# A four-stage transformer block on one core: half chunks packed, both ends of a stage rebuilt, and attention values weighed in three rounded products

## The chip, the cores and the metric

The kernel runs on one core of a Trainium2 chip. The metric is the device time of one execution in microseconds (us). Shapes are partitions x elements. PE is TensorE, PEld its weight load, DVE VectorE, ACT ScalarE, POOL GpSimd, SP the engine that issues DMAs.

## What is computed

Sixteen rows-of-tokens x[b] of 128 x 256, with a context of the same shape, go through four layers with a gated residual each:

```python
x = x + tanh(g_xattn[0]) * xattn0(layernorm(x), ctx)        # 16 heads of 8, attends over features
x = x + tanh(g_ffn[0])   * mixture(layernorm(x))            # shared expert + top 2 of 8
x = x + tanh(g_xattn[1]) * xattn1(layernorm(x), ctx)        # 16 heads of 128, 4 kv heads
x = x + tanh(g_ffn[1])   * bitlinear_ffn(layernorm(x))
# mixture: shared = (silu(x @ sh_gate.T) * (x @ sh_up.T)) @ sh_down.T     inner size 704
#          each chosen expert the same with inner size 176, weighed by its share
# xattn1:  q = rms_norm(x @ Wq), k = rms_norm(ctx @ Wk), v = ctx @ Wv, by head of 128
#          probs = softmax(q k.T / sqrt(128)); out = (probs @ v) @ Wo
# bitlinear(x, w) = quantise(rms_norm(x)) @ ternary(w).T; the FFN is
#          bitlinear(silu(bitlinear(x, w_gate)) * bitlinear(x, w_up), w_down), inner size 1024
```

## The kernel before

Each stage is a block of its own with one hand-written instruction stream per engine; between engines stand counting semaphores (`wait(engine, semaphore, count)`), and a stage ends in a barrier of all engines. Nothing is scheduled by a planner: the order in the code is the order on the engine. Names in the profile have a letter ahead of them: m_ is the mixture, c_ the second attention, d_ the bitlinear layer. x is the residual, which stays in SBUF.

**Rounded products.** Where fp32 accuracy is wanted, an operand is split into a part `hi`, rounded to the format fp32r by an ACT copy, and `lo` = value - hi by a DVE subtraction; a product is then the three matmuls hi*hi, lo*hi, hi*lo, accumulated in one PSUM bank.

**Mixture.** The shared expert takes its 704 inner columns in `SHARED_CHUNKS` = 6 chunks of 128, the last one padded with zeros, for four groups of four tiles (512 tokens). PE's order is `up(m+1)`, then `down(m)`. `up` (L837 to L839) projects gate and up of one chunk, 12 matmuls of 128x512; `down` (L857 to L859) adds the chunk to four tiles, three matmuls of 128x256 per tile; two tiles share a bank `acc`, and at a group's first chunk a product of a zero row clears each of the two banks (L853). ACT does silu and the copy `h_hi`, DVE the product and `h_lo`. At a group's end DVE adds the banks to x (L1052), and PE's L853 waits for that. Then come 39 expert row tiles: per tile a transposition (L866), gate and up (L882 to L884), a transposition of the hidden rows (L891), and `row_down` with six matmuls of 128x256 (L902 to L904), three for each half of the 176 = 128 + 48 inner rows, the second half padded with zeros. DVE serves each tile with three instructions (L1057, L1062, L1072).

**Second attention.** Step b of a loop over 16 batches works on batch b (scores, softmax, weighing, output) and on batch a = b + 1 (projections k, v, q0 to q3, their norms, transpositions). Per head group i (four heads, 512 columns) the softmax runs: PE score (L1475); DVE maximum by head (L1654) and subtraction into `probs` (L1657); ACT exponential in place (L1821); DVE sum by head (L1662) and reciprocal (L1664); POOL `norm`, a multiplication (L1953). PE then transposes (L1465), ACT copies to `p_t`, and `weigh` multiplies `v` by `p_t` in plain fp32:

```python
nc.tensor.matmul(pv[:], v_sb[b.parity][:, i, :], p_t[i % 2][:], start=True, stop=True)   # L1485
```

The result is split into `o_hi` (ACT) and `o_lo` (DVE) for `project_out` (L1498 to L1500). A projection's norm is ACT square, DVE sum of squares (L1631), POOL two-step root (L1945, L1948), DVE `scale` (L1643). Ahead of the loop stands a prologue for batch 0, with `WARM` = 8 matmuls of filler (L1558) while nothing else is ready. Behind the loop the last batch has no successor, so no projections lie between its steps.

**Bitlinear.** A prologue on DVE and ACT turns the row statistics of all 16 tiles into quantiser columns (L2151 to L2192); POOL rounds tiles 2 and 3 (`round_x`, L2323 to L2334), and then alternates `inverse_root` (L2342, L2345) with further tiles. DVE's quantisation of the hidden rows of tile 0 waits for `inverse_root(0)`.

## Time and profile before

| what | value |
|---|---|
| median of three runs (lowest, highest) | 1044.88 us (1043.64, 1048.96) |
| the profiled execution, its own time | 1040.57 us |
| its span | 1039.0 us, granted clock 0.971 |
| first attention | 0 to about 287 us |
| mixture, shared expert / expert rows | about 290 to 406 / 406 to 495 us |
| second attention | 496.4 to 945.1 us |
| bitlinear | 945.1 to 1039.0 us |
| busy: PE, DVE, ACT, POOL | 927.2 (89%), 761.2 (73%), 561.5 (54%), 350.3 (34%) us |

Busy is the time in which an engine executed something. PE's 89% is an average over stages; what a removed instruction is worth depends on whether PE is what ends last in that stage, so the stages are read one by one.

### The profile page before, as it was taken

What the parts mean: (1) busy time and instruction counts of PE and PEld (TensorE: products, weight loads), DVE (VectorE), ACT (ScalarE), POOL (GpSimd) and SP (SyncE); (2) the same over time, 40 slices, a digit from 0 to 9 for tenths busy, and PEclk for the clock granted to TensorE, in tenths of its full rate; (3) what the DMA queues carried; (4) which work ended last, traced back from release to release, by engine and by line L of the source; (5) the groups of instructions that cost most, each with busy time, mean ns of one, the idle gap of its engine ahead of it and who ended that gap; (6) DMA issues with size and microseconds to landing.
All of it is one profiled execution on the core that took longest, in us unless ns stands there. A gap on an engine that the chain in (4) does not pass through costs nothing. (4 is left out here: it accounts for less than half of the span.)

```text
span 1039.0 us, 20833 instructions
## 1 busy us (share of the span) xinstructions
PE 927.2 (89%) x6671; PEld 725.1 (70%) x6678; DVE 761.2 (73%) x1443; ACT 561.5 (54%) x1088; POOL 350.3 (34%) x485
## 2 busy tenths in 40 slices
PE   3889999989798889999689999999999999985775
PEld 1555555555787778999568888888888888872554
DVE  5788888883486433555678888888888888775986
ACT  1268888876343323665444555555555555544775
POOL 4102222113117400000544455544445554332771
PEclk9999999999699899999899999999999999998999
DMA  5255555442135220553300000000000000000001
GB/s 172 74 164 171 160 160 159 155 137 77 52 102 168 91 82 26 159 182 124 94 18 17 11 27 25 25 26 25 25 25 26 25 31 0 1 1 1 21 25 36
DMA packets 63212, 75.32 MB, mean 72 GB/s; under 512 B 11155, under 2 KB 52068, under 8 KB 63140
## 3 DMA queue, kind: packets, MB, share of 16 engines
q1 hardware_dynamic: 60068, 66.00, 20.1%
q0 software_dynamic: 3072, 8.39, 2.5%
q8 instruction: 41, 0.67, 0.3%
q14 instruction: 31, 0.25, 0.1%
HBM read 40.35 MB, written 21.10 MB: 59 GB/s over the span
## 5 line engine op out<-in xcount | busy, mean ns | idle before, releaser
L521 ACT ACTIVATE a_probs<-a_p 128x512 f32<-128x512 f32 x256 | 140.0, 595 | 54.3 <-PE a_p L313 52.1
L400 DVE TENSOR_REDUCE a_mx<-a_p 128x4 f32<-128x1024 f32 x128 | 153.2, 1218 | 13.9 <-PE a_p L291 13.8
L313 PE MATMUL a_p<-a_stack 32*128 32x256 f32 x512 | 92.5, 328 | 16.5 <-ACT a_probs L521 13.8
L313 PEld LDWEIGHTS a_p<-a_stack 32*128 32x128 f32 x512 | 60.4, 184 | 62.7 <-ACT a_probs L521 43.6
L1812 ACT ACTIVATE c_sq<-c_pj 128x512 f32<-128x512 f32 x77 | 45.9, 596 | 82.6 <-PE c_pj L1424 81.6
L1498 PE MATMUL c_out<-c_late_hi,c_o_hi 128*128 128x256 f32 x256 | 85.8, 335 | 4.8 <-DVE c_o_lo L1669 3.6
L1974 POOL DMA_INDIRECT c_gathered<-results_dram,index x32 | 34.3, 1073 | 153.6 <-DVE c_wqk L1750 146.0
L1948 POOL TENSOR_TENSOR c_rms<-c_ms,c_half_neg 128x4 f32<-128x4 f32 x80 | 81.1, 1013 | 12.2 <-POOL c_ms L1945 0.6
L1953 POOL TENSOR_TENSOR c_probs<-c_probs,c_inv 128x512 f32<-128x512 f32 x64 | 66.3, 1036 | 37.9 <-DVE c_inv L1664 37.9
L291 PE MATMUL a_p<-a_stack 31*128 31x256 f32 x512 | 67.4, 347 | 7.0 <-DVE a_mx L400 4.1
L1500 PE MATMUL c_out<-c_late_hi,c_o_lo 128*128 128x256 f32 x256 | 72.3, 282 | 0.0
L1499 PE MATMUL c_out<-c_late_lo,c_o_hi 128*128 128x256 f32 x256 | 72.2, 282 | 0.0
L1631 DVE TENSOR_REDUCE c_ssq<-c_sq 128x4 f32<-128x512 f32 x80 | 54.4, 680 | 23.7 <-ACT c_sq L1812 23.7
L1945 POOL TENSOR_SCALAR c_ms<-c_ssq 128x4 f32<-128x4 f32 x80 | 16.6, 208 | 160.1 <-DVE c_ssq L1631 159.9
L326 PE MATMUL a_pv<-a_probs,a_vst 128*32 128x256 f32 x1024 | 69.0, 387 | 0.5 <-ACT a_probs L521 0.5
L1475 PE MATMUL c_sc<-c_k_t,c_q_t 128*128 128x128 f32 x496 | 66.1, 277 | 0.0
L1485 PE MATMUL c_pv<-c_p_t,c_v 128*128 128x512 f32 x128 | 65.5, 593 | 0.7 <-issue 0.7
L1475 PEld LDWEIGHTS c_sc<-c_k_t,c_q_t 128*128 128x128 f32 x496 | 62.1, 194 | 1.3
L1801 ACT ACTIVATE c_p_t<-c_tr 128x512 f32<-128x512 f32 x64 | 38.2, 597 | 44.1 <-PE c_tr L1465 44.1
L1801 ACT ACTIVATE c_o_hi<-c_pv 128x512 fp32r<-128x512 f32 x64 | 38.2, 597 | 39.3 <-PE c_pv L1485 39.3
L1498 PEld LDWEIGHTS c_out<-c_late_hi,c_o_hi 128*128 128x128 f32 x256 | 48.6, 190 | 14.0 <-issue 7.2
L1422 PE MATMUL c_pj<-early_hi,c_in_hi 128*128 128x512 f32 x124 | 54.2, 437 | 3.0 <-DVE c_kn L1643 1.4
(375 smaller groups left out, 2675.4 us busy)
## 6 DMA issues: line engine op xcount, KB each, us to landing
a_stack<-a_split SPq DMA_DIRECT2D x48, 256.0 KB
stage<-in_mix_w_dram SPq DMA_DIRECT2D x19, 384.0 KB, 3.2
stage<-in_att_w_dram SPq DMA_DIRECT2D x10, 512.0 KB, 4.2
rows_dram<-a_zeros SPq DMA_DIRECT2D x13, 384.0 KB, 3.6
two_xn<-rows_dram SPq DMA_DIRECT2D x39, 128.0 KB, 2.5
results_dram<-kept_row_y SPq DMA_DIRECT2D x39, 128.0 KB, 1.7
a_bit_f<-in_bit_w_dram SPq DMA_DIRECT2D x12, 256.0 KB, 3.1
c_bits<-in_bit_w_dram SPq DMA_DIRECT2D x12, 256.0 KB, 2.8
```

What stands on the lines that cost most here:

```text
L291: last = nc.tensor.matmul(p1[pair][:, (2 * i + tc) * D:(2 * i + tc + 1) * D], stacks[n % SLOTS][rows, g, 0, tc * P:(tc + 1) * P], stacks[n ...
L313: last = nc.tensor.matmul(p2[k % 2][:, c * D:(c + 1) * D], stacks[n % SLOTS][rows, g, 1, c * P:(c + 1) * P], stacks[n % SLOTS][rows, g, 0, ...
L326: last = nc.tensor.matmul(pv[32 * j:32 * j + 32, u * D:(u + 1) * D], vst[n % 2][:, c, at:at + 32], probs[g % 2][:, j, c, :], start=q == 0 ...
L400: nc.vector.tensor_reduce(out, p1[pair][:].rearrange("p (i c s) -> p i c s", i=2, c=2), AX.X, ALU.max, negate=True).then_inc(s["max_done"], 1)
L521: nc.scalar.activation(probs[g % 2][:, j, :, :].rearrange("p c t -> p (c t)"), p2[k % 2][:], ACT.Exp).then_inc(s["exp_done"], 1)
L1475: last = nc.tensor.matmul(sc_of(b, i)[:, h * P:(h + 1) * P], q_t[b.parity][:, i, h * P:(h + 1) * P], k_t[b.parity][:, i, :], start=True, s ...
L1498: nc.tensor.matmul(out[:, 0:D], oh, wh, start=i == 0 and h == 0, stop=False)
L1499: nc.tensor.matmul(out[:, 0:D], oh, wl, start=False, stop=False)
L1500: last = nc.tensor.matmul(out[:, 0:D], ol, wh, start=False, stop=i == 3 and h == 3)
L1801: return nc.scalar.activation(dst, src, ACT.Copy)
L1948: nc.gpsimd.tensor_tensor(rms[:, cols], ms[:, cols], half_neg[:], ALU.pow).then_inc(s["rms_done"], 1)
L1953: nc.gpsimd.tensor_tensor(heads(probs[i][:]), heads(probs[i][:]), spread(inv[:, 4 * i:4 * i + 4]), ALU.mult).then_inc(s["norm_done"], 1)
```

## The change

Nothing of the first attention changes. In the other stages:

- **Shared expert.** Of 704 columns the last 64 now make a half chunk whose single projection holds 64 gate and 64 up rows. ACT's silu writes them 64 partitions up, DVE multiplies there, ACT copies twice, DVE's low part is written in place of one copy, so `down` takes two matmuls per tile instead of three. The zero-row matmuls go: the first matmul on a bank has `start`.
- **Expert rows.** The 48-row half holds its rows twice (hi and lo), so `row_down` takes five matmuls; DVE's product and low part become two instructions each.
- **Second attention, loop.** `weigh` is a rounded product: `v` and `p_t` become hi and lo, with a new DVE subtraction for each (`values_low`, `weights_low`). DVE's subtraction of the maximum and its sum by head go: ACT's exponential reads PSUM, one instruction per head, with the negated maximum as bias and the sum as its accumulated output. PE's score of group 1 moves ahead of the last output projection; DVE, ACT and POOL have new orders.
- **Its two ends.** `WARM` is 18; the scores of groups 0 and 1 of batch 0 and a projection of batch 1 stand among the last transpositions of the prologue; one combination of expert rows moves from the prologue into step 0. The last batch uses four banks for `pv`. Row statistics of 13 tiles are turned into quantiser columns during the last step, on POOL (two powers of 13 columns) and DVE.
- **Bitlinear.** DVE and ACT keep only the statistics of tile 15; POOL rounds tiles 2 and 3, then does a chain of 13 instructions for the three remaining columns (`late_columns`), and only then `inverse_root(0)`.

```diff
-                if j == 0:
-                    for bank in acc:
-                        nc.tensor.matmul(bank[:], zero_row[:], w_hi[0:1, 0:TOK], start=True, stop=False)
...
+                    nc.tensor.matmul(out, hi, w_hi[:, col:col + D], start=j == 0 and t % 2 == 0, stop=False)
+                    last = nc.tensor.matmul(out, hi, w_lo[:, col:col + D], start=False, stop=is_half(m) and t % 2 == 1)
+                    if not is_half(m):
+                        last = nc.tensor.matmul(out, lo, w_hi[:, col:col + D], start=False, stop=False)
...
+                    last = nc.tensor.matmul(out, hi, wl, start=False, stop=kc == 1)
+                    if kc == 0:
+                        nc.tensor.matmul(out, lo, wh, start=False, stop=False)
...
+                if m >= 2 and is_half(m - 2):
+                    wait(pe, s["mul_done"], m - 1)
...
-WARM = 8
+WARM = 18
...
-                nc.tensor.matmul(pv[:], v_sb[b.parity][:, i, :], p_t[i % 2][:], start=True, stop=True).then_inc(s["pv_ready"], 1)
+                nc.tensor.matmul(pv_of(b, i)[:], vh, p_hi[i % 2][:], start=True, stop=False)
+                nc.tensor.matmul(pv_of(b, i)[:], vl, p_hi[i % 2][:], start=False, stop=False)
+                nc.tensor.matmul(pv_of(b, i)[:], vh, p_lo[i % 2][:], start=False, stop=True).then_inc(s["pv_ready"], 1)
...
-                nc.vector.tensor_tensor(heads(probs[i][:]), heads(sc_of(b, i)[:]), spread(top[:, 4 * i:4 * i + 4]),
...
-                nc.scalar.activation(probs[i][:], probs[i][:], ACT.Exp).then_inc(s["exp_done"], 1)
+                wait(act, s["max_done"], 4 * b.number + i + 1)
+                wait(act, s["pt_tr"], 4 * (b.number - 1) + i + 1)
+                for h in range(HPK):
+                    cols, at = slice(h * P, (h + 1) * P), slice(4 * i + h, 4 * i + h + 1)
+                    last = nc.scalar.activation(probs[i][:, cols], sc_of(b, i)[:, cols], ACT.Exp, bias=top[:, at], accum_out=tot[:, at])
+                last.then_inc(s["exp_done"], 1)
...
+            def weights_low(b, i):
+                wait(dve, s["pt_read"], 4 * b.number + i + 1)
+                nc.vector.tensor_tensor(p_lo[i % 2][:], pt_of(b, i)[:], p_hi[i % 2][:].bitcast(F32), ALU.subtract).then_inc(s["p_lo"], 1)
...
-            pool.wait_ge(s["set_done"], 7)
-            pool.wait_ge(s["rq_done"], 1)
-            for n in range(DVE_ROUNDS, AHEAD):
+            for n in range(FIRST_ROWS, AHEAD):
                 round_x(fixed(n))
+            late_columns()
             paired_loop(pool, 0, B - AHEAD, step)
```

On PE in a steady step of the second attention, around the weighing of head group 0, before:

```order
L1424 MATMUL c_pj<-early_hi,c_in_lo 128x512
L1485 MATMUL c_pv<-c_p_t,c_v 128x512
L1465 MATMUL c_tr<-ident,c_probs 128x128 x4
L1445 MATMUL c_tr<-ident,c_qn 128x128 x4
L1422 MATMUL c_pj<-kept_x_hi,c_in_hi 128x512
```

and in the changed kernel:

```order
L1450 MATMUL c_pj<-early_hi,c_in_lo 128x512
L1513 MATMUL c_pv<-c_p_hi,c_v_hi 128x512
L1514 MATMUL c_pv<-c_p_hi,c_v_lo 128x512
L1515 MATMUL c_pv<-c_p_lo,c_v_hi 128x512
L1491 MATMUL c_tr<-ident,c_probs 128x128 x4
L1471 MATMUL c_tr<-ident,c_qn 128x128 x4
```

One fp32 matmul, which the chip runs as two records, has become three of the rounded kind; the last of them reads the low part that DVE makes. On DVE from the start of the step of batch 1, before (c_kn is the scaled k, c_ssq the sum of squares of a projection):

```order
L1654 TENSOR_REDUCE c_top<-c_sc 128x4
L1657 TENSOR_TENSOR c_probs<-c_sc,c_top 128x512
L1631 TENSOR_REDUCE c_ssq<-c_sq 128x4
L1662 TENSOR_REDUCE c_tot<-c_probs 128x4
L1664 RECIPROCAL c_inv<-c_tot 128x4
L1643 TENSOR_TENSOR c_kn<-c_pj,c_rms 128x512
```

and in the changed kernel:

```order
L1695 TENSOR_REDUCE c_top<-c_sc 128x4
L1672 TENSOR_REDUCE c_ssq<-c_sq 128x4
L1695 TENSOR_REDUCE c_top<-c_sc 128x4
L1700 RECIPROCAL c_inv<-c_tot 128x4
L1684 TENSOR_TENSOR c_kn<-c_pj,c_rms 128x512
L1700 RECIPROCAL c_inv<-c_tot 128x4
L1718 SCALAR_TENSOR_TENSOR x<-c_out,gates,x 128x256
L1704 TENSOR_TENSOR c_v_lo<-c_pj,c_v_hi 128x512
L1672 TENSOR_REDUCE c_ssq<-c_sq 128x4
L1709 TENSOR_TENSOR c_p_lo<-c_tr,c_p_hi 128x512
```

Subtraction and sum have left DVE; the low parts of `v` and of `p` have come, and the maxima of two groups stand early. On POOL where the bitlinear stage begins, before:

```order
L2323 TENSOR_TENSOR d_xs<-x,d_mean 128x256
L2327 TENSOR_TENSOR d_xs<-d_xs,d_amax 128x256
L2331 TENSOR_TENSOR d_xs<-d_xs,d_magic 128x256
L2334 TENSOR_TENSOR d_xq<-d_xs,d_magic 128x256
L69 UNCONDITIONAL_BRANCH
L69 ISA
L2342 TENSOR_SCALAR d_hms<-d_ssq 128x1
L2345 TENSOR_TENSOR d_hr<-d_hms,d_half_neg 128x1
```

and in the changed kernel (the chain behind the rounding of tile 3; after it come L2459, L2460 and then the root of tile 0):

```order
L2418 TENSOR_TENSOR d_xq<-d_xs,rows_magic 128x256
L2448 TENSOR_SCALAR rows_rstd<-rows_mv 128x3
L2449 TENSOR_TENSOR rows_rstd<-rows_rstd,rows_half_neg 128x3
L2450 TENSOR_TENSOR rows_rms<-rows_rstd 128x3
L2451 TENSOR_TENSOR rows_rms<-rows_rms,rows_mv 128x3
L2452 TENSOR_SCALAR rows_rms<-rows_rms 128x3
L2453 TENSOR_TENSOR rows_rms<-rows_rms,rows_half_neg 128x3
L2454 TENSOR_TENSOR rows_rms<-rows_rms,rows_rstd 128x3
L2455 TENSOR_TENSOR rows_amax<-rows_amax,rows_rms 128x3
L2456 TENSOR_SCALAR rows_unit<-rows_amax 128x3
L2457 TENSOR_TENSOR rows_amax<-rows_unit,rows_minus_one 128x3
L2458 TENSOR_TENSOR rows_amax<-rows_amax,rows_rms 128x3
```

Between the rounding of tile 3 and the root of tile 0 there now stands that chain.

## Rows read from the trace of the kernel before

**Rows 1.** Stages in windows: each engine's busy us, PE's clock, DMA share, GB/s.
```profile
290.00:406.00 116.00, 106.55 (x571) 91.67 (x570) 60.51 (x116) 39.02 (x65) 35.28 (x32) 0.94 0.30 99
406.00:494.00 88.00, 87.03 (x633) 83.41 (x632) 50.32 (x130) 53.62 (x160) 0.00 (x0) 1.00 0.46 145
538.72:907.67 368.95, 363.51 (x2298) 305.01 (x2296) 306.99 (x579) 196.17 (x346) 176.96 (x247) 1.00 0.07 20
```

**Rows 2.** Timeline of PE in the shared expert: start, duration, instruction.
```profile
302.88 0.39 PE L839 MATMUL m_u<-m_x_lo,early_hi 128*128 128x512 f32 x1
303.12 0.28 PE L857 MATMUL m_acc<-early_hi,kept_h_hi 128*128 128x256 f32 x1
303.24 0.28 PE L858 MATMUL m_acc<-early_lo,kept_h_hi 128*128 128x256 f32 x1
```

**Rows 3.** Waits of PE, shared expert (285 to 410): total us, times, longest.
```profile
PE m_acc L853 <- DVE x L1052: 9.3, 3, 3.1
```

**Rows 4.** Timeline of PE at one group's start in the shared expert.
```profile
354.89 1.03 PE L853 MATMUL m_acc<-early_hi,m_zero_row 1*128 1x512 f32 x2 [3.12 <-DVE x L1052]
```

**Rows 5.** Groups by line, expert rows: count, busy us, mean ns, idle before.
```profile
L1057 DVE TENSOR_TENSOR m_x_lo<-m_misc,m_x_hi 128x256 fp32r<-128x256 f32 x39 | 16.5, 422 | 22.1 <-ACT m_x_hi L1143 22.1
...
L1062 DVE TENSOR_TENSOR two_xn<-two_xn,m_g 128x176 f32<-128x176 f32 x39 | 13.0, 333 | 14.5 <-ACT two_xn L1178 14.5
```

**Rows 6.** Timeline of PE in the prologue of the second attention.
```profile
507.62 0.44 PE L1396 MATMUL c_tr<-ident,c_xn 128*128 128x128 f32 x2 [3.30 <-DVE c_xn L1599]
...
510.07 0.63 PE L1424 MATMUL c_pj<-early_hi,c_in_lo 128*128 128x512 f32 x1
...
530.81 0.50 PE L1422 MATMUL c_pj<-early_hi,c_in_hi 128*128 128x512 f32 x1 [1.39 <-DVE c_kn L1643]
```

**Rows 7.** Timeline of PE in a steady step: weighing, then the next instruction.
```profile
892.38 1.02 PE L1485 MATMUL c_pv<-c_p_t,c_v 128*128 128x512 f32 x2
893.24 0.60 PE L1445 MATMUL c_tr<-ident,c_qn 128*128 128x128 f32 x4
```

**Rows 8.** Groups by line, steady steps (540 to 905): DVE's removed kinds and a low part.
```profile
L1657 DVE TENSOR_TENSOR c_probs<-c_sc,c_top 128x512 f32<-128x512 f32 x55 | 38.0, 691 | 3.3
L1669 DVE TENSOR_TENSOR c_o_lo<-c_pv,c_o_hi 128x512 fp32r<-128x512 f32 x55 | 37.5, 682 | 0.6 <-ACT c_o_hi L1801 0.2
L1662 DVE TENSOR_REDUCE c_tot<-c_probs 128x4 f32<-128x512 f32 x55 | 37.5, 681 | 4.2 <-ACT c_probs L1821 2.5
```

**Rows 9.** Timeline of ACT: back-to-back instructions of 256 and 512 columns, and an accumulator read.
```profile
411.63 0.38 ACT L1143 ACTIVATE m_x_hi<-m_u 128x256 fp32r<-128x256 f32 x1
411.91 0.38 ACT L1143 ACTIVATE m_x_hi<-m_misc 128x256 fp32r<-128x256 f32 x1
...
880.33 0.62 ACT L1821 ACTIVATE c_probs<-c_probs 128x512 f32<-128x512 f32 x1
880.85 0.81 ACT L1846 ACTIVATE c_bits<-c_bits,c_magic,bit_scale 128x512 f32<-128x512 f32 x1
...
957.40 0.19 ACT L2273 ACTIVATION_READ_ACCUMULATOR d_sq<-d_h 128x1 f32 x1
957.50 1.24 ACT L2267 ACTIVATE d_sg<-d_g,d_gate_a 128x512 f32<-128x512 f32 x2
```

**Rows 10.** Timeline, last batch's first scores to the bitlinear's first root (PE, POOL, DVE).
```profile
911.42 1.01 POOL L1948 TENSOR_TENSOR c_rms<-c_ms,c_half_neg 128x4 f32<-128x4 f32 x1
...
919.43 0.83 PE L1475 MATMUL c_sc<-c_k_t,c_q_t 128*128 128x128 f32 x6
...
945.11 0.06 DVE L2143 MEMSET d_eps<- 128x1 f32 x1 [0.34 <-PEq L1354]
...
951.72 0.61 POOL L2323 TENSOR_TENSOR d_xs<-x,d_mean 128x256 f32<-128x256 f32 x1 [20.46 <-DVE d_xq L2190]
...
957.76 0.19 POOL L2342 TENSOR_SCALAR d_hms<-d_ssq 128x1 f32<-128x1 f32 x1
958.09 0.56 POOL L2345 TENSOR_TENSOR d_hr<-d_hms,d_half_neg 128x1 f32<-128x1 f32 x1
```

More of the change, by code:

```diff
@@ L1501, in project_out, with step @@
                 last.then_inc(s["out_ready"], 1)
-            def step(b, do_b=True, do_a=True, do_x=True, before=True):
+            def step(b, do_a=True, do_x=True, do_b=True, before=True, begun=False, next_scores=False):
                 a = b.plus(1)
-                if do_b:
+                if not begun:
                     score(b, 0)
-                if do_a:
+                if do_a and not begun:
                     project(a, 0)
+                if not begun:
+                    score(b, 1)
                 if do_b and before:
@@ L1567, in _ @@
             transpose_in(fixed(1))
-            for i in range(1, 4):
-                transpose_q(first, i)
-            step(fixed(0), before=False)
+            transpose_q(first, 1)
+            score(first, 0)
+            transpose_q(first, 2)
+            project(fixed(1), 0)
+            score(first, 1)
+            transpose_q(first, 3)
+            step(fixed(0), before=False, begun=True)
             step(fixed(1))
             paired_loop(pe, 2, B - 2, step)
-            step(fixed(B - 2), do_x=False)
+            step(fixed(B - 2), do_x=False, next_scores=True)
             b = fixed(B - 1)
-            score(b, 0)
             score(b, 1)
@@ L1681, in row_statistics, with aggregate, chain, ranges @@
                     nc.vector.tensor_reduce(extreme[:, bass.ds(b.number, 1)], xres[:, b.number, :], AX.X, op)
+            def aggregate():
+                for b in range(READY_ROWS):
+                    last = nc.vector.bn_aggr(rows["mv"][:, b, :], stats[:, b, :])
+                last.then_inc(s["aggr_done"], 1)
+            def chain(instruction):
+                instruction.then_inc(s["row_chain"], 1)
+                dve.wait_ge(s["row_chain"], next(steps))
+            def ranges():
+                dve.wait_ge(s["aggr_done"], 1)
+                mean, up, down = rows["mv"][:, done, 0], rows["amax"][:, done], rows["unit"][:, done]
+                chain(nc.vector.tensor_copy(rows["mean"][:, done], mean))
+                chain(nc.vector.tensor_tensor(up, shared["row_max"][:, done], mean, ALU.subtract))
+                chain(nc.vector.tensor_tensor(down, mean, shared["row_min"][:, done], ALU.subtract))
+                nc.vector.tensor_tensor(up, up, down, ALU.max).then_inc(s["range_done"], 1)
@@ L1683, in clamp_bits, with first_rows @@
+            def first_rows(b):
+                part = qn[b][:, 0:D]
+                chain(nc.vector.tensor_scalar(part, xres[:, b, :], rows["mean"][:, b:b + 1], rows["amax"][:, b:b + 1],
+                                              ALU.subtract, ALU.mult))
+                nc.vector.tensor_scalar(rows["first_xq"][:, b, :], part, ROUND, ROUND, ALU.add, ALU.subtract)
             def clamp_bits(b):
@@ L1739, in step @@
                     split_in(b.plus(2))
-                if do_b:
+                if not drain:
                     split_out(b, 3)
@@ new lines, in _ @@
+            for n in range(READY_ROWS, B):
+                last = nc.vector.bn_aggr(mv[:, n, :], stats[:, n, :])
+            last.then_inc(s["stats_done"], 1)
+            dve.wait_ge(s["stats_done"], 2)
+            tt = nc.vector.tensor_tensor
+            nc.vector.tensor_copy(mean[:, late], mv[:, late, 0])
+            tt(amax[:, late], shared["row_max"][:, late], mv[:, late, 0], ALU.subtract)
+            tt(unit[:, late], mv[:, late, 0], shared["row_min"][:, late], ALU.subtract).then_inc(s["x_chain"], 1)
@@ L2431, in halves @@
         return w.reshape(w.shape[0], 2, P).transpose(2, 1, 0)
-    rows = SHARED_CHUNKS * P
+    whole, half = sh_gate.shape[0] // P, P // 2
     out = np.zeros((P, CHUNKS * PIECE_COLS), np.float32)
```

484 lines of the change are left out of this document (272 added, 212 removed).

## The prediction

> **What bounds the kernel now.** I read the stages in windows first [rows 1], since the page's 89% for PE is an average, and then, stage by stage, the waits of PE and the timeline where it waits. In the shared expert PE is busy 106.55 of 116.00 us, and the waits name one gap: three stalls, 9.3 us together, at the start of a group, where PE waits for DVE to add the last group to x [rows 3]. In the expert rows PE is busy 87.03 of 88.00 us. In the steady stretch of the second attention, from the k transpositions of step 0 to those of step 14, it is busy 363.51 of 368.95 us: 26.35 us per batch (368.95 / 14), 25.96 busy and 0.39 idle. So in these three stretches a matmul taken out of PE's stream is worth its whole spacing as long as DVE and ACT keep up; DVE is at 307 of 369 us in the loop, ACT at 196. At both ends of the second attention and at the start of the bitlinear layer PE waits instead (the gaps in [rows 6], and 25.7 us from the last batch's first scores to the barrier [rows 10]); there the chain of latencies counts, not the matmuls. The first attention is untouched.
>
> **Shared expert: -9.5 us.** Neighbouring projections start 0.24 us apart and neighbouring `down` matmuls 0.12 apart [rows 2]. The half chunk drops 6 projections and 4 `down` matmuls per group: 6 x 0.235 + 4 x 0.12 = 1.9, times 4 groups = 7.5. The zero-row pair took 1.03 us behind a stall [rows 4]; three such pairs are about 2.9, of which some comes back if the matmuls that then come first behind the stall run as slowly; with the first group's pair at full speed I take 2.0. The stall itself stays, because the last `down` and DVE's addition follow each other as before, and what lies between them on PE is one whole `up`. The new wait of PE for the product two chunks back has one chunk of PE's work, 12 projections and 12 `down` matmuls or 4.2 us, as its cover; without the cover it would cost ACT's and DVE's two instructions, about 1.2 us per group. ACT's second copy and DVE's half-height operations lie beside PE, which is busy where they run. Bounds -8 (zero rows only 0.5) to -11 (2.9, and part of the stalls).
>
> **Expert rows: -4.2 us.** One of six `down` matmuls goes per tile: 39 x 0.12 = 4.7. In exchange DVE gets two more instructions per tile. Its three instructions take 0.42 + 0.33 + 0.42 us, and before two of them it waits for ACT 36.6 us in all, 0.94 per tile [rows 5]; an extra instruction of some 0.18 us each fits, but it stands in the chain PE, ACT, DVE, PE, and every fourth tile DVE also splits weights. I take 0.5 off. Bounds 0 (the chain becomes late by as much as PE gains) to -4.7.
>
> **Prologue of the second attention: -4.5 us.** The trace shows PE idle 3.30 us before the first transpositions, then projections that take 0.63 us where others take 0.39 [rows 2], and 1.39 us waiting for the scaled k at 530.81 [rows 6]. Ten more filler matmuls end before 507.62, so they cost nothing, and keep PE active to within a microsecond of its first real work. Following the new order by hand with the trace's durations, the first two scores and the first projection of batch 1 now fill the waits for the scaled q, and the projection that starts at 530.81 starts at about 526. What limits it there is DVE's scaled k, which now stands behind the early combination of expert rows (an estimate of 1.8 us: four DVE instructions of some 0.42 each [rows 5]). Bounds -3 to -6.
>
> **Loop: -9 us.** PE: a weighing takes 0.86 us from its start to the next instruction [rows 7]; three rounded matmuls of 512 columns take 3 x 0.235 = 0.70 [rows 2]. That is 0.16 x 4 = 0.64 per batch, and 25.96 becomes about 25.3. DVE: four subtractions of 0.69 and four sums of 0.68 go, five low parts of 0.68 come [rows 8]: 2.1 us less per batch, so DVE has room. ACT: a 512-column exponential starts 0.52 us before its successor, and 256 columns take 0.28 [rows 9], so 128 columns are some 0.16; an accumulator read is followed 0.10 later and lasts 0.19. Four of each are 4 x 0.26 = 1.05 if they overlap as these rows do, and 4 x (0.27 + 0.19) = 1.84 if each ends before the next. No row shows four in turn; I take 1.3, nearer to the rows that overlap. ACT's 14 us per batch become 17 of about 26: no bound, but the latency counts. Hand replay of a steady step: PE's transposition of group 2 needs the low part of group 1, which comes 12.1 us plus one group of exponentials after the step's first score, while PE is free at 13.3; so it waits when that group takes over 1.2 us, here 0.1. Weighing of group 2 waits 0.2 for the split of group 1's output, which on ACT now stands behind an exponential and a copy, and the projection of the next k waits 0.1 for DVE's split of the normalised x. With 0.4 of waits the period is 25.7: -0.65 x 14 = -9. Bounds: 0 (waits eat it all) to -14.7 (no waits, 25.3).
> The Trainium skill, page "ScalarE: Activation LUTs", section "Rules for kernel authors", speaks against the split: it gives about 0.3 us per ACTIVATE plus 0.83 ns per element, so that four of 128 columns would be, as an estimate from that page, 1.62 us where one of 512 is 0.73. The trace has 0.52 for the latter [rows 9], so the measurement is the lower; by the page's figure the period would be 26.0 and the loop's gain some 5 us.
>
> **End of the second attention and start of the bitlinear layer: -2.7 us.** Count from the last batch's first scores, 919.43. The barrier is passed 25.7 us later, and the root that lets tile 0 go on ends at 958.65, 39.2 later [rows 10]. New: row statistics of tile 15 (three DVE instructions of about 0.42, by the same shape in [rows 5]) move behind the barrier, and the reordered drain gives about 0.5: the barrier at 23.9. POOL's two powers of 13 columns stand between its `norm`s there; a power took 1.01 for 4 columns and 0.56 for one [rows 10], 0.15 per column, so each is 2.4 us, and the replay has PE work under it. Behind the barrier POOL starts at once and rounds tiles 2 and 3 in 6.0 us (951.72 to 957.76). Then, ahead of the root of tile 0, comes the new chain: three powers of three columns at 0.86 and ten small ones at 0.33 [rows 10], 5.9 us. The root ends at 23.9 + 6.0 + 5.9 + 0.2 + 0.9 = 36.9, 2.3 earlier than now, though the first product would be ready far sooner: most of what the shorter DVE and ACT prologue saves goes into POOL's queue. DVE's quantisation of tile 0 waits there, and PE behind it. With a little for tiles that are further on by then I take -2.7. Bounds: 0 to -6, the latter if the pieces of POOL's chain overlap.
>
> **Sum.** -9.5 - 4.2 - 4.5 - 9 - 2.7 = -29.9. On the profiled execution, 1040.57 us with a span of 1039.0 and 1.57 around it, that is 1010.7. The median of the three runs, 1044.88, is 4.3 above that execution; on it the forecast is 1015.0.
>
> **Rivals.** (1) Slower: the loop becomes bound by the chain from the maximum over four exponentials, `norm`, transposition, copy and low part, which PE now waits for before the next transposition and the third rounded matmul. For it speaks that the chain got one DVE instruction and three ACT instructions longer; against it that the replay finds 1.2 us of room and only one group of four on the path. The rest gains 20.9, so the loop must lose 20.9 / 14 = 1.5 per batch: a period of 27.85, 2.5 us of waits, reached when a group of exponentials takes 3.7 us, twice my upper bound. At 4.2 us the period would be 28.3 and the total 1044.9 - 20.9 + 28 = 1052. (2) The loop gains nothing: the same chain, with a group near 1.84 us or with waits on DVE that the replay misses; period 26.3, total 1024. The page's figure above stands between this and the forecast, at 1019. (3) The expert rows keep their tile time, since DVE's extra instructions lengthen the chain, so that the change does not do there what it says: +4.2, total 1019; with (2) and no gain at the bitlinear start (POOL's chain longer than 8 us) 1031. (4) The replay's waits are absent and the bitlinear start gains its 6: 1015 - 5.7 - 3.3 = 1006.
>
> **How the numbers follow.** About 0.5% (5 us) is what a measurement of this kernel can tell from no change. Chances: the forecast within some 5 us 0.42, rival 4 and beyond 0.17, rival 2 or 3 alone 0.20, both together 0.10, gains that nearly cancel 0.05, rival 1 0.06. Range: the sum of the low ends is -11 - 4.7 - 6 - 14.7 - 6 = -42 (1002.5), that of the high ends -11 (1034); all ends at once are unlikely, yet the terms share causes, so I keep 1002 to 1033. Faster 0.89, same 0.05, slower 0.06.
>
> **What would show it right or wrong.** Right: no zero-row group left and the stalls at group starts still about 3 us; an expert row tile 0.11 us shorter; two k transpositions 25.7 us apart in the loop, with PE waiting for `p_lo` by tenths; an exponential group of 1.1 to 1.5 us; the root of tile 0 about 37 us after the last batch's first scores, behind POOL's chain. Wrong: PE's waits in the loop over 1 us per batch, DVE named before the gate product of the expert rows, or the last batch's barrier no earlier than 25 us after its first scores.

## The result, and the profile after

The changed kernel takes 1039.93 us (median of 20 runs, 1035.88 to 1050.78) where the kernel before takes 1044.72 (20 runs, 1043.50 to 1055.43): a ratio of 0.9946, 95% interval 0.9922 to 0.9969. It is faster by 4.8 us where 29.9 were forecast, and 1039.9 lies above the range of 1002 to 1033.

The two profiled executions are closer to each other than the medians: 1040.57 us before, 1040.69 after (spans 1039.0 and 1038.4). The execution profiled before was faster than any of its 20 timed runs, so some 4 us between profiles and medians can't be put on a stage. The table goes by the two profiles. Its stages are cut at PE's instructions: first `up`, first row transposition, first transposition of x, the k transpositions of steps 0 and 14, and the end of the first root in the bitlinear layer.

| stage | before | after | difference | forecast |
|---|---|---|---|---|
| shared expert | 122.94 | 114.78 | -8.2 | -9.5 |
| expert rows | 90.28 | 92.04 | +1.8 | -4.2 |
| prologue | 42.26 | 38.49 | -3.8 | -4.5 |
| loop, 14 batches | 368.95 (26.35 each) | 374.32 (26.74) | +5.4 | -9 |
| last batch to first root | 50.98 | 52.75 | +1.8 | -2.3 |
| from the first root to the end | 80.35 | 82.86 | +2.5 | -0.4 |

Two stages gained most of what was forecast, and the four others, forecast to gain 16, lost 11.5. The same view as [rows 1], cut at these marks except that the first line starts at 285.00 (each engine's busy us with its count, PE's granted clock, DMA share, GB/s):

```profile
285.00:397.94 112.94, 101.98 (x545) 88.93 (x544) 66.07 (x129) 45.75 (x74) 33.47 (x32) 0.92 0.32 102
397.94:489.98 92.04, 87.16 (x595) 79.05 (x594) 61.32 (x206) 54.54 (x162) 0.00 (x0) 1.00 0.45 141
489.98:528.47 38.49, 32.91 (x152) 26.23 (x152) 26.72 (x52) 20.94 (x51) 23.44 (x31) 0.87 0.23 69
528.47:902.79 374.32, 361.44 (x2353) 312.27 (x2352) 281.96 (x541) 242.44 (x739) 176.06 (x247) 1.00 0.07 20
902.79:955.54 52.75, 38.49 (x234) 31.38 (x235) 28.29 (x82) 26.01 (x75) 25.52 (x44) 0.89 0.00 1
```

In the expert rows PE is idle 4.9 us where it was idle 2.2 over the whole stage; in the loop 12.9 (0.92 per batch) where it was idle 5.4. DVE has less to do in the loop, 282 us for 307, and still PE waits for it. The waits of PE name the operands (engine, tile and line <- releaser: us in total, times, longest); first the loop, 529 to 902:

```profile
PE c_pj L1448 <- DVE c_in_lo L1666: 4.2, 12, 0.4
PE c_pv L1513 <- DVE c_o_lo L1714: 3.8, 14, 0.3
PE c_tr L1461 <- DVE c_p_lo L1709: 3.6, 13, 0.4
```

Each falls once in nearly every batch, and each is a low part. What one costs is more than its idle time: neighbouring projections last 0.40 us and start 0.235 apart, so they overlap, and behind a wait that overlap is lost. The cost is therefore read from starts. The timeline of PE in the step from 689.04 to 715.86, around its four waits (start, duration, instruction):

```profile
694.59 0.40 PE L1450 MATMUL c_pj<-kept_h_hi,c_in_lo 128*128 128x512 f32 x1
695.26 0.47 PE L1513 MATMUL c_pv<-c_p_hi,c_v_hi 128*128 128x512 f32 x1 [0.27 <-DVE c_o_lo L1714]
...
701.34 1.06 PE L1501 MATMUL c_sc<-c_k_t,c_q_t 128*128 128x128 f32 x8
702.76 0.49 PE L1448 MATMUL c_pj<-early_hi,c_in_hi 128*128 128x512 f32 x1 [0.37 <-DVE c_in_lo L1666]
...
707.72 0.39 PE L1450 MATMUL c_pj<-early_hi,c_in_lo 128*128 128x512 f32 x1
708.18 0.50 PE L1448 MATMUL c_pj<-early_hi,c_in_hi 128*128 128x512 f32 x1
...
715.25 0.40 PE L1450 MATMUL c_pj<-kept_h_hi,c_in_lo 128*128 128x512 f32 x1
715.86 0.66 PE L1461 MATMUL c_tr<-ident,c_kn 128*128 128x128 f32 x4 [0.21 <-DVE c_p_lo L1709]
```

A projection is followed 0.235 us later when nothing holds PE, and a score of eight some 0.81 later. So 695.26 is 0.43 late, 702.76 is 0.61, 708.18 is 0.23 and 715.86 is 0.38: 1.6 us in a step of 26.82. Without them the step is 25.2; the forecast gave PE 25.3.

### The profile page after: what moved, and what is told of

It is laid out like the page before. It is cut to its first block and busy times, and to the rows that moved or that the text cites. A ratio compares the mean times of both kernels' runs of the same rounds, so it can differ in the third digit from the quotient of the medians.

```text
span 1038.4 us, 21273 instructions
## 1 busy us (share of the span) xinstructions
PE 921.7 (89%) x6658; PEld 729.4 (70%) x6665; DVE 740.1 (71%) x1468; ACT 616.4 (59%) x1538; POOL 359.5 (35%) x506
## 5 line engine op out<-in xcount | busy, mean ns | idle before, releaser
L1921 ACT ACTIVATE c_probs<-c_sc,c_top 128x128 f32<-128x128 f32 x248 | 87.9, 369 | 43.7 <-DVE c_top L1695 43.5
L2049 POOL TENSOR_TENSOR c_rms<-c_ms,c_half_neg 128x4 f32<-128x4 f32 x80 | 81.1, 1014 | 12.2 <-POOL c_ms L2046 0.6
L1528 PE MATMUL c_out<-c_late_hi,c_o_hi 128*128 128x256 f32 x256 | 75.8, 296 | 1.6 <-DVE c_o_lo L1714 1.6
L1709 DVE TENSOR_TENSOR c_p_lo<-c_tr,c_p_hi 128x512 fp32r<-128x512 f32 x64 | 43.7, 682 | 25.9 <-ACT c_p_hi L1898 25.9
L1448 PE MATMUL c_pj<-early_hi,c_in_hi 128*128 128x512 f32 x120 | 51.6, 430 | 7.1 <-DVE c_in_lo L1666 4.2
L1898 ACT ACTIVATE c_p_hi<-c_tr 128x512 fp32r<-128x512 f32 x64 | 38.7, 604 | 27.2 <-PE c_tr L1491 27.2
L1695 DVE TENSOR_REDUCE c_top<-c_sc 128x4 f32<-128x512 f32 x62 | 42.4, 684 | 16.1 <-PE c_sc L1501 16.1
```

Source lines behind the costliest of these rows:

```text
L1528: nc.tensor.matmul(out[:, 0:D], oh, wh, start=i == 0 and h == 0, stop=False)
L1921: last = nc.scalar.activation(probs[i][:, cols], sc_of(b, i)[:, cols], ACT.Exp, bias=top[:, at], accum_out=tot[:, at])
L2049: nc.gpsimd.tensor_tensor(rms[:, cols], ms[:, cols], half_neg[:], ALU.pow).then_inc(s["rms_done"], 1)
```

## The experiments

All are the changed kernel with one edit, the last two with several, and are timed against the kernel before on the same chip. The edits are shown with shortened names and without the lines between. Stage times are from their profiles, cut as in the table.

### The changed kernel once more

> The changed kernel itself, on the chip and in the call of the next three, so that their stages can be set beside it. By stage as in its first profile: 92.0 us from the first expert row transposition to the first transposition of the second attention, 38.5 in the prologue, 26.75 per batch in the loop (14 batches, 374 us), 39.6 from the k transpositions of step 14 to the barrier, 96 in the bitlinear stage, each within 0.5 us; ratio 0.992 to 0.997. If a stage moves by more than 1 us from one profile to the next, what is read from one profile is worth less than that.

1041.41 us (10 runs), ratio 0.9956 (0.9933 to 0.9978). Expert rows 92.01, loop 374.20 (26.73 per batch), last batch to first root 52.57: within 0.2 of the table. The prologue took 37.48, the shared expert 113.82, and the part from the first root to the end 85.86. Over all profiles of kernels that have the changed kernel's code there, the shared expert took 110.7 to 116.3 us and the last part, but for the runs that spread POOL's chain, 81.4 to 85.9. So the +2.5 of the table's last line is smaller than this spread and its size is not shown, though all these values lie above the 80.35 of the one profile before; and the shared expert's -8.2 is one value between -6.7 and -12.2. The loop and the rows hardly vary: with the changed code for the stage, the loop took 374.1 to 374.4 us and the rows 91.6 to 92.0.

### The loop: weighing in plain fp32 again

```diff
-  nc.tensor.matmul(pv, v_hi, p_hi, start=True, stop=False)
-  nc.tensor.matmul(pv, v_lo, p_hi, start=False, stop=False)
-  nc.tensor.matmul(pv, v_hi, p_lo, start=False, stop=True)
+  nc.tensor.matmul(pv, v_sb[b.parity][:, i, :], p_t[i % 2][:], start=True, stop=True)
```

and without DVE's `values_low` and `weights_low`; the four exponentials and all else stay.

> Only the weighing of the second attention is as before, one plain fp32 matmul: no low parts of the values and the probabilities. The exponentials by head on PSUM and the new orders stay. Theory (the loop lost its gain to PE's waits for low parts that DVE and ACT make too late, about 1.6 us per batch): PE's sum rises by 0.64 per batch to 25.9, the wait of the k transposition for the low part goes, and DVE has 3.4 us less to do per batch, so that the waits at the first projection and the third weighing shrink: 26.2 per batch, the loop 7 us shorter than in the changed kernel. Rival (the four exponentials with their accumulator reads, 1.38 us a group, are what delays): the period stays at 26.8 or rises to 27.4 with PE's sum.

1023.02 us, ratio 0.9767 (0.9725 to 0.9808). The loop took 366.12 us, 26.15 per batch, and the last batch up to the bitlinear layer's first transposition 33.49 where the changed kernel takes 39.6. So the three rounded products cost 0.59 per batch and 6 us at the end, though they save PE some 0.4 us per batch: a weighing takes 0.76 us in the mean of the changed kernel's loop (0.69 to 0.79), where the plain one takes 0.86 [rows 7]. Of the three waits one is left, and it is short (waits of PE, 530 to 890):

```profile
PE c_pv L1512 <- DVE c_o_lo L1702: 2.3, 14, 0.2
```

### The loop: the softmax of before, with rounded weighing

```diff
+  DVE: tensor_tensor(probs[i], sc, spread(top), subtract)    # behind the maximum
-  ACT: four activation(Exp, bias=top, accum_out=tot) from PSUM
+  ACT: activation(probs[i], probs[i], Exp)
+  DVE: tensor_reduce(tot, probs[i], add)                     # ahead of the reciprocal
```

> Only the softmax of the second attention is as before: DVE subtracts the maximum and sums by head, ACT has one exponential per group. The rounded weighing and the new orders stay. Theory (DVE's and ACT's late low parts delay PE): DVE gets 5.5 us more per batch, some 25.6 of the period, and stands ahead of the low parts more often: 27.5 per batch or more, the loop at least 10 us longer. Rival (the exponentials delay): with 0.52 us a group again the period falls to 26.2 or less, the loop 8 us shorter.

1072.3 us, ratio 1.0246 (1.0211 to 1.0281): slower than both. The loop took 401.31, 28.67 per batch. With the rounded products kept, splitting the exponentials was therefore not the loss; without it, with eight more DVE instructions per batch, the low parts come later still (waits of PE, 530 to 890; the first was 3.6):

```profile
PE c_tr L1461 <- DVE c_p_lo L1714: 10.9, 12, 0.9
PE c_pj L1448 <- DVE c_kn L1684: 6.7, 12, 0.6
```

### The loop: only the order on DVE and ACT

The first of three moves DVE's `combine(b + 3)` behind the two splits that PE waits for at a step's end:

```diff
-  if do_x and do_c: combine(b.plus(3))
   if do_x: split_in(b.plus(2))
   if not drain: split_out(b, 3)
+  if do_x and do_c: combine(b.plus(3))
```

> The changed kernel with one swap on DVE in the loop: the combination of expert rows (two additions, mean and variance, 1.9 us from first to last) stands behind the low part of the normalised x and the last output's low part, not ahead of them. Theory (PE's waits are DVE instructions that stand behind others): the wait at the first projection of a step, 0.57 us, goes and the period falls from 26.74 to 26.2, the loop 374.3 to 367. Rival (the four waits are one chain, and what is taken from one comes back at the next): the period stays above 26.6.

1036.76 us, ratio 0.9915 (0.9887 to 0.9944); loop 372.80, 26.63 per batch. The wait for `c_in_lo` went, and one for the scaled k came (`c_kn`, 6.9 us, 13 times): the rival's outcome.

The second also moves the copies and low parts ahead of squares and sums that are not yet needed:

```diff
 ACT:
+  evacuate_p(b, 1); split_out(b, 0)    # were behind square(a, 2)
   square(a, 2)
+  split_out(b, 1)                      # was behind evacuate_p(b, 2)
   exp(b, 3)
 DVE:
+  weights_low(b, 1)                    # was behind total(b, 2)
   total(b, 2); split_out(b, 0)
+  sum_squares(a, 2)                    # was ahead of total(b, 2)
+  split_out(b, 1)                      # was behind weights_low(b, 2)
   scale(a, 2); sum_squares(a, 3); weights_low(b, 2)
```

> The swap of the run before, and the orders around the low parts: ACT copies the probabilities and the output ahead of the squares of the next projection and ahead of the last group's exponentials, DVE makes the low part of the probabilities ahead of the reciprocal and the sums of squares. Theory: three of the four waits (0.38, 0.44, 0.57 us per batch) go or shrink to 0.4 together: period 25.7, loop 360, 14 us less than in the changed kernel. Rival (the chain through the exponentials and the low part is too long whatever the order): above 26.4.

1031.48 us, ratio 0.9857 (0.9829 to 0.9885); loop 364.96, 26.07 per batch, between the two theories. The same instructions in another order gave back 0.67 of the 1.04 by which the period had missed the forecast. No low part is waited for any more (waits of PE, 530 to 890):

```profile
PE c_pj L1448 <- DVE c_kn L1684: 7.0, 13, 0.9
PE c_tr L1471 <- DVE c_qn L1684: 2.7, 12, 0.2
```

The third keeps these orders and puts `combine` between the first maximum and the first sum of squares of a step, so that it no longer stands ahead of the next step's maxima.

> The loop with the orders of the run before it (copies and low parts ahead), and the combination of expert rows moved once more: from the end of a step, where it now delays the scaled k of the next step by its 1.9 us, to the gap in which DVE waits for the first square of a step (1.44 us idle). Theory (PE's sum is 25.2 per batch, what is above it is order): the wait for the scaled k, 7.0 us in 13 steps, goes: 25.5 per batch, the loop 357 to 359. Rival (the wait comes back at the next low part): above 26.0.

1027.18 us, ratio 0.9814 (0.9791 to 0.9837); loop 363.71, 25.98 per batch, mostly the rival's outcome. The wait for `c_kn` fell only to 5.9 us in 13 times. It ends the chain from a batch's first projection through ACT's square, DVE's sum, POOL's root and DVE's `scale`. Whether it yields to yet another order was not tried.

### The expert rows: six `down` matmuls and three DVE instructions again

```diff
-  last = nc.tensor.matmul(out, hi, wl, start=False, stop=kc == 1)
-  if kc == 0:
-      nc.tensor.matmul(out, lo, wh, start=False, stop=False)
+  nc.tensor.matmul(out, hi, wl, start=False, stop=False)
+  last = nc.tensor.matmul(out, lo, wh, start=False, stop=kc == 1)
```

and on DVE one product of 128x176 and one subtraction of 128x256 instead of two of each.

> The expert rows as before: six down matmuls per tile, and one DVE instruction each for the product and the low part. Theory (DVE's two more instructions per tile, 0.20 and 0.29 us, stand in the chain of a tile and behind every fourth tile's weight split): the stage gets shorter though PE gets 0.12 us more per tile: tiles of 2.20 us instead of 2.26, the stage 90.3 instead of 92.0. Rival (PE's work sets the tile, and the first profile's tiles were slow by chance): 39 x 0.12 = 4.7 us longer, 96.7.

1038.06 us, ratio 0.9911 (0.9877 to 0.9945); the rows took 90.49 us, 1.55 less than the changed kernel's 92.04 with one matmul more per tile; the two later runs with the old rows took 90.19 and 89.89. The waits of PE before the gate product, first in the changed kernel (400 to 488):

```profile
PE m_g L884 <- DVE m_x_lo L1067: 2.5, 7, 0.6
```

and in this one:

```profile
PE m_g L884 <- DVE m_x_lo L1066: 0.6, 1, 0.6
```

DVE's groups by line in the changed kernel's rows, which answer to [rows 5] (shapes, count, busy us, mean ns, idle before):

```profile
L1067 DVE TENSOR_TENSOR m_x_lo<-m_misc,m_x_hi 128x256 fp32r<-128x256 f32 x39 | 16.6, 424 | 11.5 <-ACT m_x_hi L1155 11.1
L1072 DVE TENSOR_TENSOR two_xn<-two_xn,m_g 128x176 f32<-128x176 f32 x39 | 13.0, 334 | 15.8 <-ACT two_xn L1195 15.6
L1085 DVE TENSOR_TENSOR m_x_hi<-m_u,m_x_hi 64x128 fp32r<-64x128 f32 x39 | 11.5, 294 | 0.5
L1083 DVE TENSOR_TENSOR m_x_lo<-m_u,m_x_hi 128x128 fp32r<-128x128 f32 x39 | 11.1, 284 | 0.4 <-ACT m_x_hi L1155 0.4
L1073 DVE TENSOR_TENSOR two_xn<-two_xn,m_g 128x48 f32<-128x48 f32 x39 | 7.7, 198 | 0.0
L1078 DVE TENSOR_TENSOR early_lo<-stage,early_hi 128x1024 fp32r<-128x1024 f32 x4 | 4.9, 1226 | 0.1
```

Two subtractions of 0.28 and 0.29 us took the place of one of 0.42, and 48 columns of product cost 0.20: 0.36 more per tile for DVE, and from the tenth tile on every fourth one 1.23 for a weight split besides (six in all; four have the name shown). DVE's idle ahead of `m_x_lo` fell from 22.1 us to 11.5, and in the tiles with a split PE waited: the six took 2.57 us in the mean, the tile behind each 2.27, and the next two 2.17 and 2.13, where a tile took 2.20 in the mean before and 2.09 was forecast.

The 1.5 us didn't reach the end. The prologue took 39.74 where the changed kernel run again took 37.48, so the two stages together took 130.2 here and 129.5 there. PE's timeline at the first transposition of that stage and at the first one of x, for the changed kernel run again:

```profile
490.69 0.41 PE L1422 MATMUL c_tr<-ident,kept_ctx 128*128 128x128 f32 x2 [1.21 <-PEq L742]
...
501.69 0.44 PE L1422 MATMUL c_tr<-ident,c_xn 128*128 128x128 f32 x2 [0.90 <-DVE c_xn L1640]
```

and with the old rows:

```profile
488.96 0.41 PE L1418 MATMUL c_tr<-ident,kept_ctx 128*128 128x128 f32 x2 [1.21 <-PEq L742]
...
500.75 0.44 PE L1418 MATMUL c_tr<-ident,c_xn 128*128 128x128 f32 x2 [3.28 <-DVE c_xn L1636]
```

The x of batch 0 waits for the gather of the expert rows: it came 11.0 us behind the stage's start in the one and 11.8 in the other, so 0.8 of the gain was gone there, and the rest within the prologue. The median is 3.3 us below the changed kernel's, but the intervals overlap, and the stages don't show where a gain would lie.

### The last batch: plain weighing there alone

```diff
+  if b.is_number(B - 1):
+      nc.tensor.matmul(pv, stage[0][:, i * HD1:(i + 1) * HD1], sq[i % 2][:], start=True, stop=True)
+      return
```

`values_low` and `weights_low` are left out there too; the loop keeps the three products.

> The changed kernel with plain fp32 weighing in the last batch alone; the loop stays as in the changed kernel. Theory (in the last batch nothing lies beside the chain, and each low part of the probabilities and of the values adds a DVE instruction of 0.69 us to it, and queues behind others): from the k transpositions of step 14 to the first transposition of the bitlinear stage 34 us instead of 39.5, as in the run with plain weighing everywhere; loop 374. Rival (that run gained there because its loop handed over earlier): 38 or more.

1032.4 us, ratio 0.9871 (0.9846 to 0.9897). The loop is unchanged (374.21), and the last batch, up to the bitlinear layer's first transposition, took 33.55 us where the changed kernel took 39.6. PE's timeline in the changed kernel shows a low part's share, and another one:

```profile
912.06 1.06 PE L1501 MATMUL c_sc<-c_k_t,c_q_t 128*128 128x128 f32 x8
...
923.38 0.55 PE L1513 MATMUL c_pv<-c_p_hi,c_v_hi 128*128 128x512 f32 x1 [2.10 <-issue]
923.73 0.63 PE L1514 MATMUL c_pv<-c_p_hi,c_v_lo 128*128 128x512 f32 x1
...
927.17 0.80 PE L1513 MATMUL c_sc<-c_p_hi,c_v_hi 128*128 128x512 f32 x1 [1.53 <-DVE c_p_lo L1709]
...
929.04 0.41 PE L1530 MATMUL c_out<-c_late_hi,c_o_lo 128*128 128x256 f32 x1
929.26 0.41 PE L1528 MATMUL c_out<-c_late_hi,c_o_hi 128*128 128x256 f32 x1
```

The waits are 2.10 and 1.53 us; with the plain product the same two are 1.38 and 0.69, shorter by 0.72 and 0.84, each about the 0.68 of a low part. Behind 934 two more of 0.71 and 0.98 face one of 0.55, which makes 2.7 us of waits in all. The rest is slow matmuls: from the first wait to 930.3, and again from 937.3 to 940.6, those of the output projection start 0.21 apart where others of that shape are 0.12 apart. Twenty-four do, which is 24 x 0.09 = 2.2 us, and the six of the two weighings in the first stretch add, as an estimate from their starts, some 1.1. That accounts for the 6 us. The windows of the last batch, first the changed kernel's behind the first wait, then its two slow stretches:

```profile
923.00:942.40 19.40, 14.86 (x73) 12.55 (x73) 9.46 (x31) 6.96 (x17) 3.23 (x6) 0.74 0.00 1
...
923.38:930.33 6.95, 5.42 (x19) 4.35 (x20) 2.65 (x6) 3.08 (x11) 2.84 (x5) 0.52 0.00 0
...
937.26:940.65 3.39, 3.39 (x18) 3.39 (x17) 1.42 (x4) 0.85 (x2) 0.00 (x0) 0.50 0.00 0
```

and the plain one's:

```profile
921.00:935.18 14.18, 11.51 (x69) 8.37 (x70) 6.72 (x26) 7.35 (x18) 4.02 (x7) 1.00 0.01 1
```

The granted clock is 0.74 behind the wait in the one, 0.52 and 0.50 in its slow stretches, and 1.00 in the other. So more of the 6 us is the clock than the waits.

### The last batch: POOL's and DVE's order

The chain of 13 columns moves behind the last `norm` on POOL, and on DVE `total(b, 0)` moves forward and the quantisers move behind the last split.

> Only in the last attention batch: POOL's chain for 13 columns (two powers of 2.42 us) stands behind the last normalisation instead of between them, DVE takes the first reciprocal ahead of the last output split of the batch before, and its quantiser columns behind the last output's low part. Theory (the powers and the order delay the normalisations): from the k transpositions of step 14 to the first transposition of the bitlinear stage 37.0 instead of 39.5 us. Rival (the low parts of the probabilities, which PE waits for 1.5 to 2.1 us each there, set the end): 39 or more; that the run with plain weighing took 33.5 there speaks for this.

1038.92 us, ratio 0.9924 (0.9901 to 0.9946). Last batch 37.98: 1.5 us better than the changed kernel run again (39.43), somewhat over half of what was expected and 1 short of the rival's bound. The other runs with the changed kernel's last batch took 38.56 to 39.70 there, so only 0.6 of it is clear of their spread. The low parts still stand in every chain, and the clock behind 926 was 0.81.

### The bitlinear start: POOL's chain in pieces

```diff
-  late_columns()                       # 13 operations in a row, ahead of step 0
-  paired_loop(pool, 0, B - AHEAD, step)
+  pieces = late_columns()              # as a generator, one operation each
+  for n in range(8):
+      step(fixed(n))
+      for _ in range(2): next(pieces, None)
+  paired_loop(pool, 8, B - AHEAD, step)
```

DVE and ACT wait for the chain's end at tile 12 instead of tile 4.

> Only in the bitlinear stage: POOL's 13 instructions for the last three columns are spread, two behind each of its steps 0 to 6, so that the root of tile 0 comes right behind the rounding of tile 3. Theory (the chain is what holds tile 0 and 6 us of PE): the root ends 7.2 us behind the first transposition of the stage instead of 13.1, and the stage ends 3 to 5 us earlier, since POOL has 0.3 to 1.2 us of room per tile in the steady part. Rival (POOL's queue is the bound of the early tiles wherever the chain stands): the end moves by less than 1 us.

1034.72 us, ratio 0.9889 (0.9868 to 0.9910), 6.7 us below the changed kernel run again. POOL's timeline in the changed kernel, from the 13-column powers over its first instruction behind the barrier to the first root:

```profile
912.92 2.42 POOL L2116 TENSOR_TENSOR rows_rstd<-rows_rstd,c_half_neg 128x13 f32<-128x13 f32 x1
...
942.38 0.61 POOL L2407 TENSOR_TENSOR d_xs<-x,rows_mean 128x256 f32<-128x256 f32 x1 [13.40 <-POOLq L1377]
...
948.38 0.19 POOL L2448 TENSOR_SCALAR rows_rstd<-rows_mv 128x3 f32<-128x3 f32 x1
...
954.64 0.19 POOL L2426 TENSOR_SCALAR d_hms<-d_ssq 128x1 f32<-128x1 f32 x1
954.98 0.56 POOL L2429 TENSOR_TENSOR d_hr<-d_hms,rows_half_neg 128x1 f32<-128x1 f32 x1
```

and with the chain in pieces:

```profile
946.29 0.61 POOL L2422 TENSOR_TENSOR d_xq<-d_xs,rows_magic 128x256 bf16<-128x256 f32 x1
946.99 0.19 POOL L2430 TENSOR_SCALAR d_hms<-d_ssq 128x1 f32<-128x1 f32 x1
947.33 0.56 POOL L2433 TENSOR_TENSOR d_hr<-d_hms,rows_half_neg 128x1 f32<-128x1 f32 x1
```

The chain is 6.3 us long (948.38 to 954.64). In pieces, the root ends 6.9 us behind the layer's first transposition instead of 13.1. From the last batch to the root the stage took 46.58 us, and the rest 82.61, within its spread: nothing shows that any of the 6 us was given back, and the median keeps them all, where 3 to 5 were expected.

### All together, rounded and plain

Rounded: the old expert rows, the third loop order, the plain last batch and the chain in pieces. Plain: the plain weighing everywhere, the old expert rows and the chain in pieces.

> Everything together, with the rounded weighing kept in the loop: expert rows as before, the loop's orders with the early combination, plain weighing in the last batch, POOL's chain for the last columns spread. If the stages add: rows 90.4, loop 358, 34 to the bitlinear stage, its end 6 us earlier at most: 1040 - 1.5 - 16 - 5.5 - 5 = 1012 us, ratio 0.968. If what is taken out comes back elsewhere: 1022 or more.

> The plain weighing everywhere, with the expert rows as before and POOL's chain for the last columns spread: 1022.4 - 1.5 - 5 = 1016 us, ratio 0.970; loop 366, 33.5 to the bitlinear stage. It tells whether the rounded weighing, once its orders are right, is worth anything: the rounded one should be 4 to 8 us faster in the loop.

Rounded 1017.23 us, ratio 0.972 (0.9697 to 0.9743); plain 1019.18, ratio 0.9726 (0.9693 to 0.9758). Both beat both kernels, and the timing can't tell them apart; 1012 and 1016 were expected if all gains added. In the rounded one the rows took 90.19 us, the loop 363.91 (25.99 per batch), the last batch to the first root 40.25; the second window is its last batch behind 910:

```profile
526.60:890.51 363.91, 354.77 (x2354) 313.59 (x2352) 278.14 (x540) 240.81 (x739) 175.47 (x247) 1.00 0.07 21
...
910.00:923.89 13.89, 11.52 (x69) 8.38 (x70) 6.61 (x25) 7.05 (x18) 3.73 (x7) 1.00 0.00 1
```

The loop and the end add: against the changed kernel run again, -10.3 in the loop and -12.3 from the last batch to the root make -22.6 of the 24.2 by which the medians differ. The old rows again add nothing: -1.8 in their stage, +2.9 in the prologue. The plain loop takes 26.15 per batch, 0.16 more than the rounded one here, 2.2 us in 14 where 4 to 8 were expected. This does not price the products alone: the plain loop keeps the changed kernel's order and the rounded one has the rewritten order, and no run has a plain loop in the rewritten order. In the same order, that of the changed kernel, the rounded products lose 0.59.

## Why the prediction was wrong, step by step

**What held.** The shared expert gained 8.2 us of 9.5, with its stalls where they were: 9.3 us in three before [rows 3], 10.2 in three after. The prologue gained 3.8 of 4.5. In the loop PE's own sum came to 25.2, in the step read above, where 25.3 was forecast; that is partly luck, since a weighing took 0.76 us and not 0.70, and so saved some 0.4 per batch and not 0.64. The group of four exponentials, which no row of before showed, came to 1.38 us where 1.3 was assumed, with the reads overlapping. ACT's timeline of one group, its last read and what follows it (712.43 to 713.81):

```profile
712.43 0.37 ACT L1921 ACTIVATE c_probs<-c_sc,c_top 128x128 f32<-128x128 f32 x1 [1.43 <-DVE c_top L1695]
712.69 0.19 ACT L1921 ACTIVATION_READ_ACCUMULATOR c_probs<-c_sc,c_top 128x1 f32 x1
...
713.72 0.21 ACT L1921 ACTIVATION_READ_ACCUMULATOR c_probs<-c_sc,c_top 128x1 f32 x1
713.81 0.61 ACT L1909 ACTIVATE c_sq<-c_pj 128x512 f32<-128x512 f32 x1
```

By the price per ACTIVATE and per element in the Trainium skill, page "ScalarE: Activation LUTs", section "Rules for kernel authors", the estimate for it was 1.62, which spoke against the split; the measured 1.38 is lower. The run with the old softmax, 2.46% slower than before, decides for the split where the rounded products are kept. POOL's prices held too: 2.42 us for 13 columns (2.4 forecast) and 6.3 for the chain (5.9).

**The loop, the largest miss: -9 forecast, +5.4 measured.** The step that failed is "with 0.4 of waits the period is 25.7". The waits were 1.6 us. The replay knew all three low parts and found 0.1, 0.2 and 0.1 us where the rows show 0.38, 0.43 and 0.61, with a fourth stall of 0.23. It took too little for what stands ahead of each low part on its engine. The second and third reorderings show this cause: with the same instructions, 26.74 became 26.07 and 25.98. The first alone moved the wait to another operand and gave 0.1. The plain weighing shows the price: 26.15 without the two kinds of low part. So rival (2), the loop gains nothing, came true and went beyond its 26.3; rival (1) did not, the group of exponentials being 1.38 and not 3.7. What is left when the order is rewritten, 0.3 over the forecast period and 0.7 over the forecast sum of PE, goes with the waits for `c_kn` and `c_qn`; their cause is open.

**The expert rows: -4.2 forecast, +1.8 measured.** "I take 0.5 off" for DVE's extra instructions failed, with its bound of 0. Rival (3) named the mechanism, and the run with six matmuls shows it: with one matmul more and two DVE instructions fewer the stage is 1.55 us shorter. An extra instruction was put at 0.18 us; the split of the subtraction cost 0.16 and the extra product 0.20, so the prices held. What was wrong was the room: the 0.94 us per tile that DVE spent waiting for ACT is a mean over tiles, and every fourth tile has a split of 1.23 us in it, whose delay reaches into the tile behind it. The forecast had a second fault that this miss hides: in the runs with the old rows a shorter stage was given back in the prologue, in part where x waits for the gather.

**The end: -2.7 forecast, +4.3 measured, of which 2.5 may be the spread of unchanged code.** The step that failed is the replay of the last batch, "the barrier at 23.9", 1.8 us earlier than before. POOL's first instruction behind the barrier starts at 942.38, 30.3 us behind the last batch's first scores at 912.06. Those scores now stand earlier in the step, so it is better read from the k transpositions of step 14: the barrier came 39.6 us behind them, where before it came 37.4, so 2.2 later. The replay went with the reordering and left out that each group's low part stands in a chain without cover, where the loop's is partly hidden, and that the granted clock falls there. The run with a plain last batch shows the size, 6 us, of which 2.7 are waits and some 3.3 the clock; the two orders on POOL and DVE were worth 0.6 to 1.5. From the barrier to the root it took 13.2 us where 13.0 was forecast, so POOL's chain cost what was forecast; that it could be spread at no cost elsewhere was not seen.

**The range.** The terms were taken as sharing causes, and they did, but in one direction: in the loop, the expert rows and the last batch an extra instruction on DVE stood behind others in a fixed order. Rivals 2 and 3 together, with no gain at the bitlinear start, gave 1031; a loop, rows and an end that got worse were in no bound of their terms. "Gains that nearly cancel", which is what came, had a chance of 0.05. All three signs of being wrong came: PE's waits cost 1.6 us per batch (0.92 of it idle), DVE stood ahead of the gate product, and the barrier came 30.3 us behind the first scores.

## What to carry to other kernels

Splitting an operand in two to save matmul time puts one more instruction into the chain that feeds the matmul, so the gain is the matmul time minus what that instruction waits behind on its engine; rewrite that engine's order together with the product, or leave the product plain (which of the two is better here is not shown). Room on an engine is read in the fullest repetition (here every fourth tile), not as a mean. In a last iteration, with no successor to fill the waits, take the shorter chain, and put a serial chain that is needed late in pieces between work that is needed early.

## What the runs showed of the hardware that was not expected

TensorE's granted clock fell inside the last batch, to its lower level of 1.2 GHz, and twice: in the changed kernel it was 0.52 from the end of a wait of 2.10 us to 930.3, and 0.50 from 937.3 to 940.6, behind waits of 0.71 and 0.98 us. In the changed kernel run again the matmuls behind a wait of 2.09 us ran at 0.97, and the clock fell only behind the next, of 2.41. The run with the reordered drain waited 2.25 and 1.84 us and showed 0.81 behind 926. In the run with the softmax of before no wait in the last batch is above 1.41 us, and yet the clock was 0.83 up to the next stage (first line). In all four runs with plain weighing there, whose longest wait is 1.27 to 1.38 us, it stayed at 1.00, and so it did in the kernel before, whose waits in its last batch are 0.72 to 1.50 us (second line):

```profile
954.71:974.81 20.10, 14.44 (x75) 12.00 (x74) 11.93 (x34) 6.51 (x11) 5.22 (x7) 0.83 0.01 1
...
926.00:945.10 19.10, 11.66 (x68) 8.47 (x68) 8.58 (x19) 4.97 (x10) 3.12 (x3) 1.00 0.00 0
```

So the fall went with the rounded last batch in these runs, and not with the longest wait alone; what in it sets off the fall is open, since no run varied one wait by itself.

A second surprise is an ACT instruction with an accumulator read: four in turn start 0.345 us apart (1.38 / 4), so the 0.2 us that a read shows as busy lies mostly under its neighbours.
